# A two-layer attention and mixture-of-experts block: GpSimd's gathers and scatters in a loop with copied indices, and the second expert weight read in place

## What was changed

GpSimd's program becomes a loop of eight tiles (the first two passes and the last scatters are written out). Since an indirect DMA takes its index column at a fixed address, four columns at a time are copied on GpSimd from `take` or `give` to small tiles `take4` and `give4`, and a semaphore `indexed` is waited on before they are used. Each indirect DMA has an instruction that raises a semaphore, `passed`, ahead of it. The scatter now stands eight tiles behind the gather, not five; there are four buffers of gathered rows (six before) and eight of results (six before). VectorE's copy of w2 is left out: TensorE reads the expert's number into a register of its own and its w2 matmuls take their moving operand from the resident `w2` at that register's address. The loops of the other engines go by eight tiles. 72 tiles remain 72 (a multiple of six and of eight).

```diff
@@ -46,7 +46,7 @@
 FC = FF // P
 PAIRS = 2 * TILES
 STEP = 8
-UNROLL = 6
+UNROLL = 8
 
 XTILES = -(-((PAIRS * P + E_N * (P - 1)) // P) // UNROLL) * UNROLL
 
@@ -1246,44 +1246,80 @@
 def experts(nc, tag, xn_dram, y_dram, take, give, tile_expert, w1, w2, ident, gathered, put, turn_no):
 
 
+    XB, YB = len(gathered), len(put)
     N = XTILES // UNROLL
-    LATER = UNROLL - 1
-    R0 = N * turn_no
+
+
+    G0, P0 = 2 * N * turn_no, N * turn_no
     with ExitStack() as ctx:
         sb = lambda n, s, d=F32: ctx.enter_context(nc.sbuf_tensor(f"{tag}_{n}", s, d))
         sem = lambda n: ctx.enter_context(nc.semaphore(f"{tag}_{n}"))
         ps = lambda n: [ctx.enter_context(nc.psum_tensor(f"{tag}_{n}{i}", [P, CH], F32)) for i in range(2)]
         t_bank, h_bank, y_bank = ps("t"), ps("h"), ps("y")
-        xg = [sb(f"xg{i}", [P, D]) for i in range(UNROLL)]
+        xg = [sb(f"xg{i}", [P, D]) for i in range(XB)]
         xT = [sb(f"xT{i}", [P, P]) for i in range(2)]
         w1e = [sb(f"w1e{i}", [P, FF]) for i in range(2)]
-        w2e = [sb(f"w2e{i}", [P, FC, D]) for i in range(2)]
         hs = [sb(f"hs{i}", [P, FC, P]) for i in range(2)]
-        yo = [sb(f"yo{i}", [P, D]) for i in range(UNROLL)]
-        turned, xT_ready, w1_ready, w2_ready = sem("turned"), sem("xT_ready"), sem("w1_ready"), sem("w2_ready")
+        yo = [sb(f"yo{i}", [P, D]) for i in range(YB)]
+        take4 = [sb(f"take4_{i}", [P, 4], U32) for i in range(2)]
+        give4 = [sb(f"give4_{i}", [P, 4], U32) for i in range(2)]
+        indexed, turned, xT_ready, w_ready = sem("indexed"), sem("turned"), sem("xT_ready"), sem("w_ready")
+        passed = sem("passed")
         h_made, h_ready, y_made, y_ready = sem("h_made"), sem("h_ready"), sem("y_made"), sem("y_ready")
         block = ctx.enter_context(nc.Block())
 
         @block.gpsimd
         def _(pool):
-            def gather(t):
-                if t >= UNROLL:
-                    pool.wait_ge(turned, t - UNROLL + 1)
-                pool.indirect_dma_start(xg[t % UNROLL][:], None, xn_dram,
-                                        bass.IndirectOffsetOnAxis(take[:, t:t + 1], 0)).then_inc(gathered[t % UNROLL], 16)
-
-            def scatter(t):
-                pool.wait_ge(y_ready, t + 1)
-                pool.indirect_dma_start(y_dram, bass.IndirectOffsetOnAxis(give[:, t:t + 1], 0),
-                                        yo[t % UNROLL][:], None).then_inc(put[t % UNROLL], 16)
-
-            for t in range(XTILES + LATER):
-                if t < XTILES:
-                    gather(t)
-                if t >= LATER:
-                    scatter(t - LATER)
+            def take_waits():
+
+                pool.sem_inc(passed, 1)
+
+            def gather(j, r):
+                t = UNROLL * j + r
+                if not (isinstance(j, int) and t < XB):
+                    pool.wait_ge(turned, t - XB + 1)
+                take_waits()
+                pool.indirect_dma_start(xg[r % XB][:], None, xn_dram,
+                                        bass.IndirectOffsetOnAxis(take4[r // 4][:, r % 4:r % 4 + 1], 0)
+                                        ).then_inc(gathered[r % XB], 16)
+
+            def scatter(j, r):
+                pool.wait_ge(y_ready, UNROLL * j + r + 1)
+                take_waits()
+                pool.indirect_dma_start(y_dram, bass.IndirectOffsetOnAxis(give4[r // 4][:, r % 4:r % 4 + 1], 0),
+                                        yo[r][:], None).then_inc(put[r], 16)
+
+            def give_index(j, half, first):
+
+                if not first:
+                    for r in range(4 * half, 4 * half + 4):
+                        pool.wait_ge(put[r], 16 * (j + P0))
+                    take_waits()
+                nc.gpsimd.tensor_copy(give4[half][:], give[:, bass.ds(UNROLL * j + 4 * half, 4)]).then_inc(indexed, 1)
+
+            def body(j, first, second):
+                for r in range(UNROLL):
+                    if r % 4 == 0:
+                        nc.gpsimd.tensor_copy(take4[r // 4][:], take[:, bass.ds(UNROLL * j + r, 4)]).then_inc(indexed, 1)
+                        if not first:
+                            give_index(j - 1, r // 4, second)
+
+                        pool.wait_ge(indexed, (r // 4 + 1) if first else 4 * j - 2 + 2 * (r // 4 + 1))
+                    gather(j, r)
+                    if not first:
+                        scatter(j - 1, r)
+
+            body(0, True, False)
+            body(1, False, True)
+            with pool.Fori(2, N) as j:
+                body(j, False, False)
             for r in range(UNROLL):
-                pool.wait_ge(put[r], 16 * (N + R0))
+                if r % 4 == 0:
+                    give_index(N - 1, r // 4, False)
+                    pool.wait_ge(indexed, 4 * N - 2 + r // 4 + 1)
+                scatter(N - 1, r)
+            for r in range(UNROLL):
+                pool.wait_ge(put[r], 16 * (N + P0))
 
         @block.tensor
         def _(pe):
@@ -1291,12 +1327,12 @@
                 t = UNROLL * j + r
                 if not (isinstance(j, int) and t < 2):
                     pe.wait_ge(xT_ready, t - 1)
-                pe.wait_ge(gathered[r], 16 * (j + 1 + R0))
-                nc.tensor.transpose(t_bank[r % 2][:, 0:P], xg[r][:], ident[:]).then_inc(turned, 1)
+                pe.wait_ge(gathered[r % XB], 16 * (2 * j + r // XB + 1 + G0))
+                nc.tensor.transpose(t_bank[r % 2][:, 0:P], xg[r % XB][:], ident[:]).then_inc(turned, 1)
 
             def up(t, r):
                 pe.wait_ge(xT_ready, t + 1)
-                pe.wait_ge(w1_ready, t + 1)
+                pe.wait_ge(w_ready, t + 1)
                 if not (isinstance(t, int) and t < 2):
                     pe.wait_ge(h_ready, t - 1)
                 for f in range(FC):
@@ -1304,15 +1340,17 @@
                                             xT[r % 2][:], start=True, stop=True)
                 last.then_inc(h_made, 1)
 
-            def down(t, r):
+            def down(t, r, e):
                 pe.wait_ge(h_ready, t + 1)
-                pe.wait_ge(w2_ready, t + 1)
                 if not (isinstance(t, int) and t < 2):
                     pe.wait_ge(y_ready, t - 1)
                 for f in range(FC):
-                    last = nc.tensor.matmul(y_bank[r % 2][:, 0:D], hs[r % 2][:, f, :], w2e[r % 2][:, f, :],
+                    last = nc.tensor.matmul(y_bank[r % 2][:, 0:D], hs[r % 2][:, f, :], w2[:, bass.ds(e, 1), f, :],
                                             start=(f == 0), stop=(f == FC - 1))
                 last.then_inc(y_made, 1)
+
+            def expert(t):
+                return pe.value_load(tile_expert[0:1, bass.ds(t, 1)], min_val=0, max_val=E_N - 1)
 
             def body(j, first):
                 for r in range(UNROLL):
@@ -1321,14 +1359,14 @@
                     if not (first and r < 1):
                         up(t - 1, r - 1)
                     if not (first and r < 2):
-                        down(t - 2, r)
+                        down(t - 2, r, expert(t - 2))
 
             body(0, True)
             with pe.Fori(1, N) as j:
                 body(j, False)
             up(XTILES - 1, 1)
-            down(XTILES - 2, 0)
-            down(XTILES - 1, 1)
+            down(XTILES - 2, 0, expert(XTILES - 2))
+            down(XTILES - 1, 1, expert(XTILES - 1))
 
         @block.vector
         def _(dve):
@@ -1339,14 +1377,9 @@
                         dve.wait_ge(h_made, t - 1)
                     e = dve.value_load(tile_expert[0:1, bass.ds(t, 1)], min_val=0, max_val=E_N - 1)
                     nc.vector.tensor_scalar(w1e[r % 2][:], w1[:, bass.ds(e, 1), :].rearrange("p e f -> p (e f)"), 1.0, None,
-                                            ALU.mult).then_inc(w1_ready, 1)
+                                            ALU.mult).then_inc(w_ready, 1)
                     dve.wait_ge(turned, t + 1)
                     nc.vector.tensor_copy(xT[r % 2][:], t_bank[r % 2][:, 0:P]).then_inc(xT_ready, 1)
-                    if not (first and r < 2):
-                        dve.wait_ge(y_made, t - 1)
-                    nc.vector.tensor_scalar(w2e[r % 2][:].rearrange("p f d -> p (f d)"),
-                                            w2[:, bass.ds(e, 1), :, :].rearrange("p e f d -> p (e f d)"), 1.0, None,
-                                            ALU.mult).then_inc(w2_ready, 1)
 
             body(0, True)
             with dve.Fori(1, N) as j:
@@ -1364,7 +1397,7 @@
             def results(j, r, first):
                 act.wait_ge(y_made, UNROLL * j + r + 1)
                 if not first:
-                    act.wait_ge(put[r], 16 * (j + R0))
+                    act.wait_ge(put[r], 16 * (j + P0))
                 nc.scalar.activation(yo[r][:], y_bank[r % 2][:, 0:D], ACT.Copy).then_inc(y_ready, 1)
 
             def body(j, first, second):
@@ -1477,7 +1510,7 @@
                  (b_bkd[:], a["bkd"].unsqueeze(1)), (b_bv[:], bias[D:2 * D].partition_broadcast(P)),
```

(2 more changed lines are left out.)

## The computation

```python
def _L0_ffn_ref(x, router_w, w1, w2):        # E = 8, TOP_K = 2, FF = 512, D = 128
    xf = x.reshape(N, Dx)
    logits = xf @ router_w.T
    top_vals, top_idx = jax.lax.top_k(logits, TOP_K)
    gate = jax.nn.softmax(top_vals.astype(jnp.float32), axis=-1).astype(x.dtype)
    comb = jnp.zeros((N, E), dtype=x.dtype).at[jnp.arange(N)[:, None], top_idx].add(gate)
    out = jnp.zeros((N, Dx), dtype=x.dtype)
    for e in range(E):
        h = jax.nn.gelu(xf @ w1[e].T, approximate=False)
        out = out + comb[:, e:e + 1] * (h @ w2[e].T)
    return out.reshape(Bx, Tx, Dx)

x = x + attn_a(layernorm(x));  x = x + ffn(layernorm(x))
x = x + attn_b(layernorm(x));  x = x + ffn(layernorm(x))
```

## Baseline

| | |
|---|---|
| time, median of 3 | 1708.43 us (1706.42 to 1710.42) |
| profiled execution, its own time | 1706.42 us |
| span of the profile | 1704.7 us |
| mean granted TensorE clock | 0.879 |
| busy: PE, DVE, ACT, POOL | 82%, 70%, 51%, 38% |
| experts of layer a (first gather to last scatter) | 639.5 to 833.6 us |
| experts of layer b (first gather to last gather's start) | 1479.3 to 1663.5 us |

### Profiler output for the unedited kernel

How to read it: one execution, slowest core, us unless ns; L and a number is a source line. 1 busy time by engine, 2 the same in 40 slices (tenths; PEclk the granted TensorE clock), 3 DMA queues, 4 the chain that set the end, 5 groups by cost and what they waited for, 6 DMA issues and landing times. The chain is left out here.

```text
span 1704.7 us, 39335 instructions
## 1 busy us (share of the span) xinstructions
PE 1390.7 (82%) x12204; PEld 740.5 (43%) x12204; DVE 1197.4 (70%) x2847; ACT 864.7 (51%) x1382; POOL 645.3 (38%) x988
## 2 busy tenths in 40 slices
PE   4569999999997658888484999999999956688882
PEld 2323333333332537777432333333333335477772
DVE  7668888888882874444395888888888748644444
ACT  2307777777775013333253377777777730233333
POOL 3302322222221117777443122322322223377774
PEclk9759999999998558999866699999999975599996
DMA  5952221211213201111378022222221142011116
GB/s 150 309 203 64 64 71 57 75 61 61 75 53 104 64 13 47 49 49 49 89 229 288 27 77 62 61 75 64 64 68 60 49 105 67 11 50 49 49 49 162
DMA packets 146063, 143.85 MB, mean 84 GB/s; under 512 B 21137, under 2 KB 130897, under 8 KB 145745
## 3 DMA queue, kind: packets, MB, share of 16 engines
q1 hardware_dynamic: 135952, 123.89, 23.9%
q0 software_dynamic: 9216, 18.89, 4.0%
q10 hardware_dynamic: 832, 0.33, 0.1%
HBM read 71.47 MB, written 70.78 MB: 83 GB/s over the span
## 5 line engine op out<-in xcount | busy, mean ns | idle before, releaser
L932 DVE TENSOR_REDUCE ab_ways<-ab_ring 128x1 f32<-128x512 f32 (+2 forms) x576 | 363.8, 686 | 50.6 <-PE ab_ring L823 29.9
L932 DVE TENSOR_REDUCE aa_ways<-aa_ring 128x1 f32<-128x512 f32 (+2 forms) x576 | 363.8, 686 | 50.5 <-PE aa_ring L823 30.0
L761 ACT ACTIVATE aa_prob<-aa_st 128x1024 f32<-128x1024 f32 (+3 forms) x384 | 295.9, 809 | 91.0 <-PE aa_st L852 85.7
L761 ACT ACTIVATE ab_prob<-ab_st 128x1024 f32<-128x1024 f32 (+3 forms) x384 | 296.0, 809 | 89.9 <-PE ab_st L852 84.3
L725 POOL TENSOR_SCALAR_AFFINE_SELECT ab_prob<-ab_prob 128x512 f32<-128x512 f32 x128 | 81.2, 634 | 297.7 <-ACT ab_prob L761 297.7
L725 POOL TENSOR_SCALAR_AFFINE_SELECT aa_prob<-aa_prob 128x512 f32<-128x512 f32 x128 | 81.2, 634 | 297.4 <-ACT aa_prob L761 297.4
L870 PE MATMUL aa_pv<-aa_prob,v 128*32 128x512 f32 (+3 forms) x1536 | 164.3, 500 | 1.4 <-POOL aa_prob L725 1.0
L870 PE MATMUL ab_pv<-ab_prob,v 128*32 128x512 f32 (+3 forms) x1536 | 164.3, 500 | 1.4 <-POOL ab_prob L725 1.0
L848 PE MATMUL ab_st<-qL,kL 48*128 48x512 bf16 (+3 forms) x768 | 130.9, 330 | 1.7 <-ACT ab_prob L761 1.1
L848 PE MATMUL aa_st<-qL,kL 48*128 48x512 bf16 (+3 forms) x768 | 130.9, 330 | 1.5 <-ACT aa_prob L761 1.1
L852 PE MATMUL ab_st<-qS,kS 48*128 48x512 bf16 (+3 forms) x768 | 130.6, 325 | 0.0
(11 more groups left out here) (315 smaller groups left out, 2512.3 us busy)
## 6 DMA issues: line engine op xcount, KB each, us to landing
qL<-qL_parts SPq DMA_DIRECT2D x128, 96.0 KB
kL<-kL_parts SPq DMA_DIRECT2D x128, 96.0 KB
attention_rows<-aa_oT SPq DMA_DIRECT2D x32, 256.0 KB, 2.0
attention_rows<-ab_oT SPq DMA_DIRECT2D x32, 256.0 KB, 2.0
qS<-qS_parts SPq DMA_DIRECT2D x128, 48.0 KB
kS<-kS_parts SPq DMA_DIRECT2D x128, 48.0 KB
w<-in_w SPq DMA_DIRECT2D x2, 2048.0 KB, 11.8
xnT<-attention_rows SPq DMA_DIRECT2D x8, 512.0 KB, 5.9
```

The costliest lines, as they stand in the source:

```text
L761: nc.scalar.activation(prob[u % PBUF][:, ROWG * x:ROWG * (x + 1), 0:n], st[bank][:, :, 0:n], ACT.Exp, scale=SCALE).then_inc(st_free, 1)
L932: nc.vector.tensor_reduce(dst, src, AX.X, ALU.max).then_inc(ring_free, 1)
```

## Expected

GpSimd's chain of gather, scatter and gaps, 2.64 us a tile, was taken to bound the experts stages. Terms of -6 and +20 us gave +14 us a stage, +28 us in two, near 1735; forecast 1733 us, range 1704 to 1766.

## Timing with the edit

The kernel now needs 1.8% more time.

| | before | after |
|---|---|---|
| time, median | 1709.43 us (4 runs) | 1740.45 us (4 runs, 1738.12 to 1741.85) |
| profiled execution, its own time | 1706.42 us | 1740.07 us |
| span | 1704.7 us | 1738.2 us |
| experts a, first gather to the end of the last scatter | 194.0 us | 209.4 us |
| experts b, the same | 194.9 us | 207.5 us |

The changed kernel is slower by 1.83% (ratio 1.0183, 95% interval 1.0165 to 1.0201), 31 us. The two experts stages alone grew by 15.4 and 12.7 us, 28.1 us together.

A forecast was written before the change was run, and what follows sets the result against it.

The forecast's parts named there:

- edges: the first scatter later, other buffers: Experts stages: GpSimd's waits for the first results, 5.9 us less usual gaps, mostly go; about -4 us a stage.
- VectorE out of the way: Experts stages: without VectorE's w2 copy, GpSimd's indirect DMAs may meet it less on the memory side; -2 us.
- index copies with their wait: GpSimd, experts stages: 36 copies a stage, with semaphore round and register address estimated at 0.25 us each; +9 us.
- registers and raised semaphores: GpSimd, ahead of 144 DMAs: 0.08 us each if not hidden behind the running DMA; +11 us a stage.
- its way to a faster kernel: Experts stages: register work hides, copies cost only 0.11 us; +4 against -6 us a stage, 1704 us; chance of faster 0.21.
- TensorE's register load: TensorE, each experts tile: 0.42 us by VectorE's load, 2.66 us in all, under GpSimd's new 2.9; likeliest adds nothing.
- the prediction's slowest case: Experts stages: TensorE's register load uncovered, about 0.7 us a tile, makes its pace 2.95 us; time near 1755 us.

## Review

### Why the prediction was right, and where its terms were not

**The bound was read rightly.** The prediction said that in the experts stages GpSimd's chain of gather, gap, scatter, gap sets the pace and that TensorE waits for the gathers. The runs bear it out: in each of them the experts stages grew or shrank with GpSimd's chain, and TensorE's transposes went on waiting for the gather's DMA.

**The main cause of the 31 us is the wait behind the index copies.** Every fourth tile GpSimd copies four columns of indices and waits for its own copies' semaphore before the next gather. With GpSimd's program written out and no copies, the rest of the change kept, the kernel took 1699.3 us instead of 1740.5. With twice as many such stops (40 for 20 a stage) it took 1777.0 us, in one run, 0.91 us for each stop more. A stop with two copies takes 1.40 us on average in layer a and 1.36 us in layer b, from one indirect DMA's end to the next one's start, where 0.30 us is usual. The 19 stops between a stage's DMAs come to 19.7 and 19.2 us over the usual gaps. With the same number of copies moved ahead of a scatter that doesn't need them, and the wait left at the gather, the kernel took 1707.0 us and such a place 0.49 us. So about 0.9 of the 1.1 us of a stop is not the price of two copies in GpSimd's stream, which is 0.18 to 0.19 us. Some 0.70 us of it is the gap behind the copies, 0.86 us with the wait and 0.16 us without it. The rest, about 0.2 us, is that copies at the stops run longer beside VectorE's w1 copy. Where one copy and its wait stand ahead of a scatter the gap is 0.84 us too, so it goes with the wait and not with the kind of DMA behind it.

The Trainium skill ("Perfetto Trace Analysis", section "GPSIMD Engine Instruction") says that a GpSimd instruction that writes a tensor raises its semaphore only once memory has acknowledged its last bytes, while the sequencer may already take up later instructions. The trace agrees with the second half: the DMA behind the copies starts 0.16 us after them when it needn't wait, and 0.86 us when the wait stands between. The acknowledgement is not what fills these 0.86 us, if the same section is followed: it puts the reported end of such a copy at that acknowledgement, and the 0.86 us begin behind the reported end. What they consist of no run here shows.

**The sum was right by luck: two terms missed in opposite ways.** It came to +14 us a stage and the forecast was 1733 us, for 1740.5 measured. By the lengths of the stages it was +15.4 and +12.7 us. The index copies were put 10 to 12 us too low and the register work 11 us too high. Term by term, a stage:

| term | predicted | measured | from |
|---|---|---|---|
| edges: the first scatter later, other buffers | -4 us | -2.6 and -2.5 us | 190.35 us in both layers with w2 in place alone, 187.71 and 187.90 with the distance and buffers too |
| VectorE out of the way | -2 us | -3.7 and -4.5 us | 194.03 and 194.86 before, 190.35 with w2 in place alone |
| index copies with their wait | +9 us | +21.7 and +19.6 us, with the next term | 209.43 and 207.54 for 187.71 and 187.90 without copies and loop |
| registers and raised semaphores | +11 us | none in the usual gap, 0.31 us with them and 0.30 without; perhaps one gap of 2.06 us | the pairs of DMAs with no copy between them |

The failing step is the estimate of a stop as two small copies and a semaphore round, 0.25 us a copy. A full stop has two copies, so that was 0.50 us, and it took 1.1. The nearest small instruction, of 0.11 us, was too short for the copying itself (36 copies took 10.8 us in layer a, 0.30 us each) and said nothing of the wait. The other failing step gave 0.08 us to the register arithmetic and the raised semaphore ahead of each of the 144 DMAs. They lengthen the usual gap by 0.01 us at most; the prediction named that case itself, as a part of its way to a faster kernel. That way failed on the stop alone. The edge term was a little too high (-4 us for -2.6 and -2.5). The waits for the first and the last results went as it said, from 3.7 and 3.6 us over the usual gaps (w2 in place alone) to none of note. But with four buffers of gathered rows, six before, two gathers near the start of each stage had to wait for their buffer, 1.1 us in layer a and 2.0 us in layer b. In layer b the indirect DMAs were 0.9 us shorter as well.

**TensorE's register load was judged rightly.** The prediction put it at 0.42 us a tile and let it add nothing. With w2 read in place, and VectorE's copy of it left out, as the only change the kernel was faster, 1700.8 us (ratio 0.9957, 0.9939 to 0.9974). TensorE went on to wait for the gathers, 23.9 us in layer a. From a transpose to the end of that step's w2 product TensorE needs 2.36 us for 2.24 before. The 0.7 us a tile that the prediction's slowest case took for a register load had no row behind it; what is seen is these 0.12 us.

**VectorE's copy cost more than the prediction gave it.** Without it the gathers of layer a went from 1038 to 1001 ns and the scatters from 996 to 987 ns, 3.2 us together, and in layer b they took 3.9 us less. The trace of the kernel before points the same way: the 54 gathers of layer a that ran beside two of VectorE's weight copies took 1.05 us on average, the 15 beside one 0.99 us. The Trainium skill ("DMA: Bandwidth & Descriptors", section "SWDGE vs HWDGE vs iDMA") says that GpSimd writes its descriptors to memory that VectorE locks it out of in the mode with both ports. The trace agrees as far as it can: the indirect DMAs on GpSimd shrink when VectorE's weight copies are halved. That these copies run in that mode is not shown by itself.

**What stays open.** One gap of 2.06 us ahead of one scatter late in each experts stage, 1.76 us over the usual, is not explained:

```profile
806.38 0.99 POOL L1289 DMA_INDIRECT expert_rows<-ea_yo,ea_give  x1 [2.06 <-PE ea_t L1331]
```

It stands behind the same gather, the 61st, in both layers, also with two columns at a time (2.06 and 2.05 us) and with the copies moved earlier (1.46 us in both). In the three kernels whose GpSimd program is written out there is none at that place. So it may be a price of the loop, up to 3.5 of the 31 us.

The medians are 31.0 us apart. The two stages give 28.1 us of it, and the first index copy with its wait, which stands ahead of the first gather and outside these lengths, 1.1 us a stage (639.15 to 640.26 in layer a). In the two profiled executions the span grew by 33.5 us, as the profiled one of before was 3 us under its median; about 4 us lie in the projection behind the first stage:

```profile
833.57:958.90 125.33, 73.97 (x230) 30.16 (x231) 89.08 (x277) 40.05 (x82) 37.59 (x39) 0.62 0.64 204
```

```profile
849.69:979.00 129.31, 83.87 (x231) 34.55 (x232) 90.56 (x277) 40.17 (x82) 37.10 (x39) 0.54 0.62 198
```

These are the stretch's bounds, its length, the busy time of PE, PEld, DVE, ACT and POOL, the granted clock, and the DMA share and GB/s, of before and then of after. The same 230 or so matmuls were granted 0.62 and 0.54 of the full clock. In the other kernels the stretch took 126.4 us at 0.61 (copies earlier), 127.7 at 0.57 (two columns), 126.3 at 0.56 (w2 in place alone) and 128.9 at 0.55 (no copies, written out). The kernel without the copies has it nearly as long as the changed one, so the stops don't cause it; with one profile of each kernel no more can be said, and these 4 us may be no part of the change.

That an indirect DMA has to take its index column at a fixed address, the reason given for the copies, no run here tests.

### What to carry to other kernels

When a slow in-order engine sets the pace, price a small helper instruction on it by what stands behind it, not by its own length: a wait for one's own last instruction cost about 0.7 us here, and two copies in the stream 0.18. Put work between such an instruction and the wait for it. And a change of many parts can be a sum of gains and one loss: w2 in place and the longer distance gave some 10 us, the stops with the loop took 41 away, and only runs of single parts show it.

### What was not expected of the hardware

- Two small copies on GpSimd between two indirect DMAs lengthen the way from one to the next by only 0.18 us, from 0.30 to 0.48.
- A wait on GpSimd for its own copies leaves 0.86 us between the last copy's end and the next indirect DMA, whether they had two or four columns, and 0.84 us where one copy stands ahead of a scatter.
- Register arithmetic, a wait against a register's value and a raised semaphore ahead of an indirect DMA leave its usual gap of 0.30 us as it is (0.31).
- A 128x4 copy on GpSimd takes about 0.19 us alone and up to 0.49 us beside VectorE's 128x512 f32 copy.
